# Two-layer decoder block on one core: the closing sums of self-attention moved into the first key/value batches, with three smaller moves

## The edit

1. The closing block of self-attention is gone. Its rstd chain comes on VectorE behind key/value batch 0; from batch 2 on ScalarE moves two batches of y and x behind each key/value batch, and VectorE finishes a group of four every second batch. The folds on TensorE come behind batch 6 and their use on VectorE behind batch 22, where it was behind batch 4. The tiles of y live on through this stage.
2. Weights by head: the 16 copies of both layers run one by one on ScalarE, behind units 8 to 23 of self-attention. Biases by head: no matmuls; in the first stage 8 transfers write them to memory turned, and 4 read them back.
3. The key/value presets begin with the one that the loads wait for.
4. The clears of qP in both cross-attentions are made by ScalarE, and no more by GpSimd.
5. Experts: the first weights are loaded as soon as the owners of the tiles are known, and the one-hot tiles of the slots are two parts in turn in place of four. At the end of experts 0 GpSimd waits for the first context loads ahead of its gathers.
6. The start values of semaphores are added by five engines in turn, and no more by GpSimd alone.

```diff
-            for s, start in counts:
-                nc.gpsimd.sem_inc(s, start)
+            engines = (nc.gpsimd, nc.vector, nc.scalar, nc.tensor, nc.sync)
+            for n, (s, start) in enumerate(counts):
+                engines[n % len(engines)].sem_inc(s, start)
...
+        head_biases = [(a, d[f"L{n}_xattn_b{q}"]) for n in range(2) for q, a in (("q", xa[n].bq), ("k", xa[n].bk))]
+        turned_bias = nc.dram_tensor("biases_by_head", [len(head_biases), KD * P], F32, kind="Internal").ap()
+        bias_turned = sem("bias_turned")
+        later_n = 16 * (len(later_loads) + len(head_biases))
...
+                for i, (_, src) in enumerate(head_biases):
+                    for h in range(2):
+                        sp.dma_start(turned_bias[i].rearrange("(d k p h) -> h d k p", d=XD, k=KD, h=2)[h],
+                                     src.rearrange("(p h d) k -> h d k p", h=2, d=XD)[h],
+                                     allow_slow_non_contiguous=True).then_inc(bias_turned, 16)
                 for dst, src in later_loads:
                     sp.dma_start(dst, src, allow_slow_non_contiguous=True).then_inc(later, 16)
+                sp.wait_ge(bias_turned, 32 * len(head_biases))
+                for i, (dst, _) in enumerate(head_biases):
+                    sp.dma_start(dst[:], turned_bias[i].rearrange("(q h) -> q h", h=2)).then_inc(later, 16)
...
+        BY_HEAD = 2 * 2 * KD * 2
+
+        def weight_by_head(act, i):
+
+            n, k, h, query = i // 8, i // 4 % 2, i // 2 % 2, i % 2
+            if i == 0:
+                act.wait_ge(later, later_n)
+                act.activation(xa[0].bq[:], xa[0].bq[:], ACT.Copy, scale=XD ** -0.5)
+            src, dst = (xa[n].wq, xa[n].wqh) if query else (xa[n].wk, xa[n].wkh)
+            parts = src[:, k, :].rearrange("c (p h d) -> c h d p", h=2, d=XD)
+            act.activation(dst[:, k, h, :].rearrange("c (d p) -> c d p", d=XD), parts[:, h], ACT.Copy,
+                           scale=XD ** -0.5 if query else 1.0)
...
+                    if UNITS <= n < UNITS + e.BY_HEAD:
+                        e.weight_by_head(act, n - UNITS)
...
-            @block.gpsimd
-            def _(pool):
-                e.fold_wide(pool, wide_ready)
-
-            @block.tensor
-            def _(pe):
-                e.fold_pe(pe, wide_ready)
-                e.bias_rows(pe, 0, bank[2], rows_ps)
-                pe.wait_ge(rows_ready, 4)
-                e.bias_cols(pe, rows, bank[3], cols_ps)
-
-            @block.scalar
-            def _(act):
-                e.make_rstd_act(act, y_std, y_asked, y_tmp)
-                act.wait_ge(factors_ready, 1)
-                with act.Fori(0, NG) as g:
-                    for s in range(GROUP):
-                        b = g * GROUP + s
-                        one = bass.ds(b, 1)
-                        act.activation(y_all[:, b, :], y_all[:, b, :], ACT.Identity, bias=coef[:, 2, one],
-                                       scale=y_rstd[:, one]).then_inc(moved, 1)
-                        act.activation(x[:, b, :], x[:, b, :], ACT.Identity, bias=coef[:, 1, one],
-                                       scale=coef[:, 0, one]).then_inc(moved, 1)
-                act.wait_ge(e.later, e.later_n)
-                e.weights_by_head(act, 0)
-                act.wait_ge(rows_ps, 1)
-                e.rows_by_head(act, rows, bank[2], rows_ready)
-                act.wait_ge(cols_ps, 1)
-                e.bias_by_head(act, 0, bank[3])
-
-            @block.vector
-            def _(dve):
-                chain = Chain(dve, ychain)
-                e.make_rstd_dve(dve, chain, y_std, y_asked, y_mv, y_rstd[:], y_tmp, False, y_stat)
-                chain(dve.scalar_tensor_tensor(out=coef[:, 2, :], in0=y_mv[:, :, 0], scalar=-1.0, in1=y_rstd[:],
-                                               op0=ALU.mult, op1=ALU.mult))
-                chain(dve.scalar_tensor_tensor(out=coef[:, 1, :], in0=mv[:, :, 0], scalar=-HALF, in1=rstd[:],
-                                               op0=ALU.mult, op1=ALU.mult))
-                chain(dve.tensor_scalar(coef[:, 0, :], rstd[:], HALF, 1.0, ALU.mult, ALU.add))
-                dve.sem_inc(factors_ready, 1)
-                chain(dve.tensor_scalar(w.ln_g[:], w.ln_g[:], HALF, None, ALU.mult))
-                chain(dve.tensor_scalar(w.ln_b[:], w.ln_b[:], HALF, None, ALU.mult))
-                with dve.Fori(0, NG) as g:
-                    n = 3
-                    link = Chain(dve, loop_chain, g * n, n)
-                    yg = y_all[:, bass.ds(g * GROUP, GROUP), :]
-                    xg = x[:, bass.ds(g * GROUP, GROUP), :]
-
-                    dve.wait_ge(moved, ONE + g * (2 * GROUP) + 2 * GROUP)
-                    link(dve.tensor_tensor(yg, yg, wide(w.ln_g[:].unsqueeze(1), 1, GROUP), ALU.mult))
-                    link(dve.tensor_tensor(xg, xg, yg, ALU.add))
-                    link(dve.tensor_tensor(xg, xg, wide(w.ln_b[:].unsqueeze(1), 1, GROUP), ALU.add))
-                    for s in range(GROUP):
-                        e.residual_stats(dve, g * GROUP + s, s)
-                    link.close()
...
     def presets(dve):
+        if layer == 0:
+            dve.memset(ctxT[C1:P, :, 1, :], 0.0).then_inc(preset, 1)
+        else:
+            dve.memset(cnat[:, :, :, DC:CW], 0.0).then_inc(preset, 1)
         dve.memset(v[:], 0.0).then_inc(preset, 1)
-        dve.wait_ge(preset, 1)
+        dve.wait_ge(preset, 2)
         dve.memset(v[:, :, :, :, HD:VH], 1.0).then_inc(preset, 1)
         for r in range(2):
             dve.tensor_scalar(halves[:, r, :, :, NKV], ident[:, 0:4].rearrange("p (m l) -> p m l", l=2),
                               0.0, None, ALU.mult).then_inc(preset, 1)
-        if layer == 0:
-            dve.memset(ctxT[C1:P, :, 1, :], 0.0).then_inc(preset, 1)
-        else:
-            dve.memset(cnat[:, :, :, DC:CW], 0.0).then_inc(preset, 1)
...
-        ASK, HEADS, COLS = 4, 8, 10
...
+        MOVE, FOLD, ASK = 2, 6, 22
...
+            @block.gpsimd
+            def _(pool):
+                e.fold_wide(pool, wide_ready)
+
             @block.tensor
             def _(pe):
                 for i in range(B):
                     c.tensor(pe, i)
-                    if i == HEADS:
-                        pe.wait_ge(fold_chain, e.FOLDS)
-                        e.bias_rows(pe, 1, bank[0], rows_ps)
-                    if i == COLS:
-                        pe.wait_ge(rows_ready, 4)
-                        e.bias_cols(pe, rows, bank[1], cols_ps)
+                    if i == FOLD:
+                        e.fold_pe(pe, wide_ready, folded_ps)
 
             @block.scalar
             def _(act):
+                def move(b):
+                    act.activation(y_all[:, b, :], y_all[:, b, :], ACT.Identity, bias=coef[:, 2, b:b + 1],
+                                   scale=y_rstd[:, b:b + 1]).then_inc(moved, 1)
+                    act.activation(x[:, b, :], x[:, b, :], ACT.Identity, bias=coef[:, 1, b:b + 1],
+                                   scale=coef[:, 0, b:b + 1]).then_inc(moved, 1)
+
                 for i in range(B):
                     c.scalar(act, i)
+                    if i == 0:
+                        e.make_rstd_act(act, y_std, y_asked, y_tmp)
+                    if i == MOVE:
+                        act.wait_ge(factors_ready, 1)
+                    if MOVE <= i < MOVE + B // 2:
+                        move(2 * (i - MOVE))
+                        move(2 * (i - MOVE) + 1)
                     if i == ASK:
                         e.make_rstd_act(act, c_std, c_asked, ctmp)
-                    if i == HEADS:
-                        act.wait_ge(fold_chain, e.FOLDS)
-                        e.weights_by_head(act, 1)
-                        act.wait_ge(rows_ps, 1)
-                        e.rows_by_head(act, rows, bank[0], rows_ready)
-                    if i == COLS:
-                        act.wait_ge(cols_ps, 1)
-                        e.bias_by_head(act, 1, bank[1])
 
             @block.vector
             def _(dve):
+                def factors():
+                    chain = Chain(dve, y_chain)
+                    e.make_rstd_dve(dve, chain, y_std, y_asked, y_mv, y_rstd[:], y_tmp, False, y_stat)
+                    chain(dve.scalar_tensor_tensor(out=coef[:, 2, :], in0=y_mv[:, :, 0], scalar=-1.0, in1=y_rstd[:],
+                                                   op0=ALU.mult, op1=ALU.mult))
+                    chain(dve.scalar_tensor_tensor(out=coef[:, 1, :], in0=mv[:, :, 0], scalar=-ROOT, in1=rstd[:],
+                                                   op0=ALU.mult, op1=ALU.mult))
+                    chain(dve.tensor_scalar(coef[:, 0, :], rstd[:], ROOT, 1.0, ALU.mult, ALU.add))
+                    dve.sem_inc(factors_ready, 1)
+                    chain(dve.tensor_scalar(w.ln_g[:], w.ln_g[:], ROOT, None, ALU.mult))
+                    chain(dve.tensor_scalar(w.ln_b[:], w.ln_b[:], ROOT, None, ALU.mult))
+
+                rest = Chain(dve, rested)
```

(119 more changed lines are left out.)

59 lines of the change are left out of this document (15 added, 44 removed).

## The computation

```python
x = x + L0_attn(layernorm(x))           # 8 heads of 64, softmax; (layernorm(o @ W_out + b_out)*g + b + xn) * 2**-0.5
x = x + L0_xattn(layernorm(x), ctx)     # 16 heads of 16; k = ctx @ Wk.T + bk, v = ctx @ Wv.T + bv, then Wo, bo
x = x + L0_ffn(layernorm(x))            # 8 experts, top 2, width 1024, exact gelu
x = x + L1_attn(layernorm(x))           # gated units, silu, squared relu of the scores
x = x + L1_xattn(layernorm(x), ctx)     # norms of x and ctx with g and b, 16 heads of 16
x = x + L1_ffn(layernorm(x))            # 8 experts, top 2, width 512, squared relu
```

## The kernel as it stood

| what | us |
|---|---|
| median of 3 runs | 3078.24 |
| the profiled execution, its time and its span | 3081.91, 3080.2 |
| TensorE matmul, VectorE, ScalarE, GpSimd busy | 2684.6, 1539.0, 1113.8, 639.7 |
| last DMA issue of the first stage (L251), start | 36.56 |
| one bias load of 256 elements (L251), time on the queue | 0.59 |
| two closing groups of four batches on VectorE start (L845) | 458.78, 464.32 |
| last closing statistics (L239), start | 469.45 |
| the memset of p_ctxT (L1006), last of the key/value presets, busy time | 1.31 |
| last key/value matmuls of layer 0 (L955), start | 653.53 |
| first matmul of cross-attention 0 (L1249), start | 675.05 |
| slot matmuls of experts 0 (L1702), start and busy time | 1222.24, 27.55 |

### Profiler output for the unedited kernel

How to read it: one execution, slowest core, us unless ns; L and a number is a source line. 1 busy time by engine, 2 the same in 40 slices (tenths; PEclk the granted TensorE clock), 3 DMA queues, 4 the chain that set the end, 5 groups by cost and what they waited for, 6 DMA issues and landing times. The chain is left out here.

```text
span 3080.2 us, 57484 instructions
## 1 busy us (share of the span) xinstructions
PE 2684.6 (87%) x19224; PEld 2163.7 (70%) x19224; DVE 1539.0 (50%) x3250; ACT 1113.8 (36%) x2380; POOL 639.7 (21%) x660
## 2 busy tenths in 40 slices
PE   4999956969999986899999789899699999849992
PEld 2555534748888876788888667566488888848881
DVE  3777774346766666000000056555577777453334
ACT  1333352325555551233333244322155555302220
POOL 0000000014333320122222100000243333105552
PEclk8999968979999995799999899899799999759996
DMA  5001005876777741456655588300278888315666
GB/s 138 27 27 30 25 8 183 279 221 166 191 188 189 188 114 48 140 179 196 198 179 192 175 267 290 135 1 1 69 178 205 206 204 202 88 38 199 209 201 198
DMA packets 284143, 460.07 MB, mean 149 GB/s; under 512 B 73234, under 2 KB 211956, under 8 KB 284004
## 3 DMA queue, kind: packets, MB, share of 16 engines
q1 hardware_dynamic: 267236, 408.97, 46.7%
q0 software_dynamic: 16768, 49.30, 4.8%
HBM read 339.13 MB, written 119.02 MB: 149 GB/s over the span
## 5 line engine op out<-in xcount | busy, mean ns | idle before, releaser
L1386 ACT ACTIVATE x_probT<-banks 125x448 f32<-125x448 f32 x768 | 418.7, 545 | 402.1 <-PE banks L1289 392.6
L1492 DVE TENSOR_REDUCE x_neg_max<-banks 112x2 f32<-112x750 f32 x512 | 455.5, 930 | 98.6 <-PE banks L1273 98.6
L1997 PE MATMUL banks<-f_xT,f_w 128*128 128x256 f32 (+1 forms) x1680 | 371.0, 378 | 24.0 <-DMA f_b<-in_L_ffn_b 10.9
L1997 PEld LDWEIGHTS banks<-f_xT,f_w 128*128 128x128 f32 x1680 | 311.3, 197 | 77.6 <-issue 12.6
L1430 POOL TENSOR_TENSOR x_diag<-ident,x_neg_max 112x448 fp32r<-112x448 f32 x256 | 241.4, 943 | 575.2 <-DVE x_neg_max L1492 547.9
L2009 PE MATMUL banks<-f_w,f_hT 128*128 128x256 f32 x1584 | 353.5, 379 | 0.0
L1287 PE MATMUL banks<-x_diag,x_ones 112*125 112x448 f32 x768 | 324.8, 423 | 10.2 <-POOL x_diag L1430 9.4
L2009 PEld LDWEIGHTS banks<-f_w,f_hT 128*128 128x128 f32 x1584 | 295.5, 190 | 37.3
L1289 PEld LDWEIGHTS banks<-x_qP,x_kP 128*125 128x125 f32 x1536 | 291.3, 190 | 15.0
L1289 PE MATMUL banks<-x_qP,x_kP 128*125 128x224 f32 x1536 | 291.5, 271 | 0.0
L1273 PE MATMUL banks<-x_kP,x_qP 128*112 128x376 f32 x1024 | 264.3, 340 | 10.6 <-DMA x_qP<-q_halves 9.8
(11 more groups left out here) (319 smaller groups left out, 3980.2 us busy)
## 6 DMA issues: line engine op xcount, KB each, us to landing
x_kP<-k_halves SPq DMA_DIRECT2D x512, 188.0 KB, 3.6
f_w<-in_L_ffn_w SPq DMA_DIRECT2D x70, 1024.0 KB, 8.0
f_w<-in_L_ffn_w SPq DMA_DIRECT2D x70, 512.0 KB, 5.0
x_qP<-q_halves SPq DMA_DIRECT2D x512, 56.0 KB, 3.2
x_v<-v_rows SPq DMA_DIRECT2D x64, 408.0 KB, 3.2
k_halves<-p_halves SPq DMA_DIRECT2D x32, 752.0 KB, 3.6
k_halves<-f_d_halves SPq DMA_DIRECT2D x32, 752.0 KB, 3.7
q_halves<-x_q_halves SPq DMA_DIRECT2D x64, 224.0 KB, 2.3
```

The lines of the kernel that those rows point to most:

```text
L1386: act.activation(probT[:, u % 2, c].rearrange("k h t -> k (h t)"), ST[i % 2][0:KB, 0:HU * T], ACT.Exp).then_inc(exp_done, 1)
L1492: dve.tensor_reduce(mx[:, u % RING, 2 * pair:2 * pair + 2], psum[0:T, 2 * pair:2 * pair + 2, 0:NKV], AX_X, ALU.max, negate=True).then_inc( ...
L1997: last = pe.matmul(bank[1 + f % 3][:, 0:width], w1[:, r, k, f * P:(f + 1) * P], xT[:, r, k, 0:width], start=(k == 0), stop=(k == KD - 1))
```

## Expected

Short serial stages bound the kernel where the change acts, then TensorE bounds the key/value stage; 57.5 - 14 - 13 - 3 + 2 - 8 - 3 + 6 + 10 + 6 = 40.5 us, 3078.2 to about 3037; predicted 3036, 8 in 10 within 3015-3058.

## On the chip

Faster: a run takes 1.7% less time than it did.

Three runs of the changed kernel gave 3023.25 to 3029.48 us, median 3024.04; the ratio to the kernel before is 0.9833, with a 95% interval of 0.9810 to 0.9856. The profiled execution has a span of 3027.7 us, 52.5 us less.

A forecast was written before the change was run, and what follows sets the result against it.

The forecast's parts named there:

- The gap: Between self-attention's last y sum and the first key/value matmul: 64.6 us shrink to about 7, so 57.5 us are taken out.
- The folds: Inside the key/value stage: 14 us of TensorE work that had been hidden are given back.
- The closing groups: Key/value stage: four batches occupy VectorE 5.5 us, delaying TensorE's next keys 1.6 us each, 8 times, 13 us lost.
- The factors: Key/value stage: the chain of factors adds about 3 us.
- The first stage: Before self-attention: eight single-element transfers join the queue that sets this stage's end, an estimated 8 us lost.
- Copies in head order: In self-attention: the head-order copies lose about 3 us.
- Cross-attention: Clears on ScalarE remove TensorE's 4.85 us wait on GpSimd, less a later root: 3 us net each, 6 in the sum.
- First expert's weights: Experts: asked for at about 1211 us instead of 1253.63, under the slot matmuls; 5 us gained per layer, 10 in the sum.
- Start values of semaphores added by five engines: At six barriers: counts spread over five engines gain about 1 us each, 6 in the sum.
- the strongest way to the other side: Single-element transfers take tens of us before the first barrier, groups and moves block 16 batches 4 us each: about 3085 us.
- ScalarE's moves: Key/value stage: ScalarE has room for two pairs of moves, 2 us per batch.

## Looking back

### Why the time fell by 54 us where 42 were forecast

The main cause of the fall is that self-attention's closing sums, moves and folds no longer stand between self-attention and the key/value batches. TensorE's gap there went from 64.6 to 7.2 us, and the batches that now carry the work take 200.6 us in place of 177.5. With the closing work put back into a block of its own, all else as changed, the gap was 57.7 us and the batches took 175.4: the move is worth 25.3 us net by these stretches, 20.5 us by the span. By the stretches of the two traces the 52.5 us of the spans are 34.2 from the gap and the batches together, 12.9 from the two cross-attentions (with the clears back on GpSimd their stages took 15 us more, and the kernel 12 by the ratio), 10.5 from the end of experts 0 and 7.2 over all others, less 8.5 us in the first stage and 3.75 in self-attention. Of the 34.2 us, 9 come with the smaller parts: the kernel with the closing block has them, and its gap was 6.8 us shorter than in the kernel before and its batches 2.1.

- **The gap, forecast -57.5 us: -57.3.** A barrier, one memset and the first load (7.2 us) are what stays. The memset that the loads wait for now comes first: with the closing block put back the first keys came 5.0 us behind the end of its last statistics, where it was 9.0 in the kernel before (a shorter barrier is in that too).
- **The folds, forecast +14 us of TensorE: 12.5, and 1.3 behind them.** Right. With closing groups of half the size, where the groups cost TensorE nothing, the batch that carries the folds and the one behind it took 13.8 us more than with the closing work in a block of its own. The granted clock had a mean of 0.69 of full speed in the folds and 0.67 over the keys behind them, where the batches before and after show 1.00, so of the two levels (1.2 and 2.4 GHz) the lower was granted for most of it; the keys took 4.00 us in place of 2.69. In these rows, of the folds and of those keys, the number behind the engines' busy times is the granted clock:

```profile
474.80:487.20 12.40, 12.40 (x61) 10.06 (x59) 5.46 (x12) 1.87 (x4) 0.00 (x0) 0.69 0.38 132
487.30:491.00 3.70, 3.70 (x9) 2.23 (x9) 0.35 (x1) 0.57 (x1) 0.00 (x0) 0.67 0.00 0
```

- **The closing groups, forecast 1.6 us each eight times, 13 in all: seven times 1.4.** The mechanism was right: VectorE comes late to the subtraction that frees the key bank. One group falls beside the folds and costs nothing. With groups of two batches behind every batch, the same work, seven of nine waits were gone and the stage took 11.4 us less. The factors cost 1.3 us, not 3. The two waits left are that of the factors and one of 6.7 us for the context's norm factors, which the kernel before has too. In all the stage has grown by 23.1 us where 28 were summed.
- **The first stage, forecast +8 us: +8.5.** With the biases loaded in plain order, which leaves out their order by head, it ended at 41.0 us in place of 49.5 (48.0 to 52.7 in the other traces with the turned biases). The Trainium skill (DMA: Bandwidth & Descriptors, Rules for kernel authors) says that a strided last dimension becomes one descriptor per element. The page of the profile agrees: packets under 512 B rose from 73234 to 74386, by 1152, and the eight transfers have 8 x 128 = 1024 elements; with the biases in plain order it was 73234 again.
- **Copies in head order, forecast +3 us.** The profiled self-attention was 3.75 us longer, 377.05 us against 373.3. The same code took 373.8 to 374.5 us in four other traces and 377.2 and 377.4 in two: against the one trace of the kernel before the copies cost between 0.5 and 4 us, and what makes it the one or the other is open.
- **Cross-attention, forecast -6 us: -13 by the trace (5.8 and 7.1, barriers included).** The cause was right, the size was not: only TensorE's first wait of 4.85 us for GpSimd was counted, less a loss of 1.85 at the start. There was no such loss: the clears on ScalarE took 1.6 us each where GpSimd took 4.7, and normalized x was there 4.8 us behind the stage's start in place of 11.9. That brought nothing in layer 0, since the first score waits behind the loads of keys and values: 24.5 us from the stage's start both times; in layer 1 the first score came 24.2 us behind the start in place of 25.6. The clock was not counted either: around the end of TensorE's wait, from 701 to 707 us of the kernel before, the granted clock was 0.50 of full speed, the lower of its two levels, and in the changed kernel, which does the same work without the wait, it was 1.00 from 671 us on. With the clears back on GpSimd the wait (4.25 us) and the low clock behind it came back, and the two stages took 8.4 and 6.8 us more.
- **First expert's weights, forecast -10 us for both layers: about -2. This step failed.** The request went out 49 us ahead of the first tile in place of 8. But the tile waited for its gathered rows (11.5 us before, 10.8 after), and those were not moved. Only the 2.5 us behind the rows, for the biases of layer 0, went; in layer 1 rows to first product took 1.9 us both before and after.
- **Start values of semaphores added by five engines, forecast -6 us: about -3, as far as VectorE's pauses show.** The pause between the last value copy's end and the first operation of cross-attention went from 5.9 to 5.1 us, about 1 us as priced. But over the starts of the five stages from there on VectorE's idle time went from 5.96, 1.75, 4.77, 2.96 and 1.75 us to 5.14, 1.59, 3.85, 2.00 and 1.60: the two stages of experts gained next to nothing. No run undid this part alone.
- **The end of experts 0 was left out of the sum: -10.5 us. This is the largest miss.** The sum had no term for two lines: the wait of GpSimd for the first context loads ahead of its gathers, and the order of the presets (the memsets ahead of the keys and values). In the kernel before six gathers of y were issued 2 us ahead of the context loads, which TensorE needs first, and the loads waited for five presets where one concerned them. With both undone the gap from the last scatter to the first transpose of layer 1's context was 21.4 us again, where the changed kernel has 10.8. With the wait alone undone it was 12.7 us, but the next two contexts were 5 us late each, and layer 1's keys and values ended 7.6 us later behind that scatter.

The terms that were too pessimistic (the batches by 5 us, cross-attention by 7) and the one left out (10.5) outweigh those that were too hopeful (the weights by 8, the start values by 3): that the total came within 12 us is in part luck, as errors of 22 us one way and of 11 the other stand in it. By the strongest way to the other side, tens of microseconds in the first stage and 4 us in each of 16 batches, the time would have been 3085 us; ScalarE's moves cost no batch anything.

Left open: what the start values and the early weight load bring by themselves, why the routing of experts 0 was 3.1 us shorter in both changed kernels with GpSimd's wait taken out, and why gated attention, untouched but for its start values, ran 2.1 us shorter.

### What to carry to other kernels

Work that stands between two stages bound by different engines can be put under the later one; price it by what it does to the engine that bounds that stage, and cut it so small that each piece fits into the slack of one pass: here 5.5 us pieces cost 1.4 us each, and 3 us pieces nothing. Where a wait goes, the clock behind it can change too: look at the granted clock of the rows behind the wait before its price is put at the wait alone. Before an early request is given a price, look at which of the tile's inputs comes last. And at a stage's start issue first what the bounding engine needs first: two lines that order transfers brought 10 us here.

### What the runs showed of the hardware that was not expected

- VectorE is slowed by GpSimd's work on SBUF: a 112x32 operation with two SBUF inputs took 3.5 us beside GpSimd's clear, and 0.21 us beside the same clear on ScalarE. In the kernel before:

```profile
662.67 9.44 POOL L1448 TENSOR_SCALAR x_qP<-ident 128x1792 fp32r<-128x1792 f32 x2 [245.33 <-POOLq L101]
662.71 3.48 DVE L383 TENSOR_TENSOR norm_tmp<-stat 112x32 f32<-112x32 f32 x1
```

and in the changed kernel:

```profile
639.86 3.28 ACT L1342 ACTIVATE x_qP<-ident 128x1792 fp32r<-128x1792 f32 x2 [5.77 <-PEq L102]
639.92 0.21 DVE L371 TENSOR_TENSOR norm_tmp<-stat 112x32 f32<-112x32 f32 x1
```

The Trainium skill (SBUF — State Buffer, SBUF: two separate sides) has these two engines share one port pair, held by one instruction for its whole length, and ScalarE on ports of its own. The traces agree that it matters which engine makes the clear. The whole length they do not show: the 3.48 us operation ended at 666.2 us, 1.2 us before the recorded end of the first clear (GpSimd's spans are rough), and the next two of its kind took 0.21 us each.

- Transfers of single elements burden those behind them: two loads that take 0.50 and 0.43 us of the issuing queue took 3.40 and 2.69 us behind eight turning transfers. In the five other traces with the turning transfers the two took 4.7 to 6.3 us together, and in the kernel with the biases in plain order 1.7.
- The loads that wait for a store of 224 KB were issued 9.5 us after it where 3.8 MB of loads had been asked for in the 10 us before it; where the last of these loads was 9 us old, it was 2.4 us.
